# A post-norm decoder layer on eight cores: transfers in pieces, keys in plain fp32, the context's norms squared on VectorE and applied by a diagonal matmul

## The chip, the cores and the metric

The kernel runs on the 8 cores of one Trainium2 chip, the same program on each with its own inputs, without exchange between cores. The metric is the device time in microseconds (us) of the slowest core. The profile is one execution, and its page shows that execution's slowest core, core 3. Engines: PE is TensorE, DVE is VectorE, ACT is ScalarE, POOL is GpSimd, SP issues the transfers.

## What is computed

One decoder layer for x of 2 x 256 x 512 and a context of 2 x 512 x 512, all fp32:

```python
x = _layernorm(x + _L0_attn_ref(x, ...))          # causal self-attention, 32 heads of 16
x = _layernorm(x + _L0_xattn_ref(x, ctx_4096, ...))
x = _layernorm(x + _L0_ffn_ref(x, ...))           # int8-like quantized gate/up/down, I = 256
...
features_n = rmsnorm(features, fn_w)              # in _L0_xattn_ref: features is the context
Q = jnp.einsum('btd,fd->btf', text, Wq_w) + Wq_b
K = jnp.einsum('bsd,fd->bsf', features_n, Wk_w) + Wk_b
Q = rmsnorm(Q, qn_w)
K = rmsnorm(K, kn_w)
scores = jnp.einsum('btf,bsf->bts', Q, K) * scale
attended = jnp.einsum('bts,bsf->btf', jax.nn.softmax(scores, axis=-1), features_n)
```

## The kernel before

Each core takes 64 of the 512 query rows, four cores per batch. It works out the keys and values of self-attention for all 256 rows of its batch, and the cross keys for all 512 context rows. Contractions of 512 go in KC = 4 chunks of 128 (index k), outputs in 4 chunks (index c, d or f), the context's rows in ST = 4 tiles (index s), the self-attention rows in KT = 2 tiles (index t).

There is no scheduler. Each engine's program is written out by hand, and what orders the engines among each other are semaphores: `loaded[...]` for transfers, `done[...]` for results. So the order of work on an engine is the order of the lines in its block.

Three products (keys, values, cross keys) are made of rounded halves: `high(name, k)` on ScalarE copies a chunk of weights into fp32r (a format that the matmul takes in one pass), `low` on GpSimd or VectorE writes what the rounding left, and three matmuls (high by high, low by high, high by low) stand for one in fp32. Queries and most other matmuls take plain fp32.

What happens up to the point that matters, by name and line:

- SP (L195 to L211) issues everything on one queue: four transfers `first0` to `first3` (768 columns: 512 of `wk`, 256 of x), then `wq`, `cols`, `consts`, `wv`, `x_bo` (with the values' bias rows in it), `ctx` (into the tile `fn`), `xwk`, `wo`, `rows`, `xwq`, `gu`, `down`, all but the last ones whole.
- TensorE: 17 idle matmuls (L224); keys (L342), queries (L351), `scores(0)`, `scores(1)` (L236, L239); values (L369); after both values are evicted `turn_probs(0)`, `turn_probs(1)` (L248), `scores(2)`, `mix(0)` (L257, L267); `turn_context(0)`, `turn_context(1)` (L283), which are 128 x 128 transposes of `fn`; more of the same for the next chunks; then `cross_keys` (L304), between whose matmuls the rest of attention lies; then the output projection, the first norm, and a chain of small steps to the end.
- VectorE: low halves of x, `wk` and two chunks of `wv` (L693), evictions, `score_max` (L645), `values` (L670), then four passes of 128 x 512 that multiply `fn` by its norm `ctx_rms` (L730), `score_max(4)`, `score_max(5)`, `select_heads(0)`, `context_low` (L674).
- ScalarE: `high` and `copy` (L515), `exps` (L525), the four squares of the context with a running sum (L570), `rsqrt` (L511, L512), `turn` and `context_high` (L515), and `cross_keys(f)` (L542).
- GpSimd: constants, two low parts of `wv`, four of `xwk` (L840), `gu` scaled (L873), sums of squares (L885), `weigh_rows` (L878).

`cross_keys(0, ...)` on TensorE waits for all four `xwk` copies and for `context_low(2)`; `context_low(d)` waits for `context_high(d)`, and that for `turn_context(d)`. `mix(c)` waits for `turn(2c)`, `turn(2c + 1)` and, from c = 1, for `select_heads(c - 1)`.

## Time and profile before

| | |
|---|---|
| time, median of 3 runs | 89.07 us (88.19 to 90.17) |
| the profiled execution's own time | 88.23 us |
| its span, first to last instruction of core 3 | 86.3 us |
| spans of cores 0 to 7 | 85.4, 85.1, 84.9, 86.3, 84.8, 84.8, 85.1, 84.9 us |
| PE busy | 71.7 us (83%), 588 matmuls |
| DVE busy | 42.7 us (50%) |
| ACT busy | 38.0 us (44%) |
| POOL busy | 28.6 us (33%) |
| HBM read | 11.34 MB |
| chain that ended last | PE 49%, DVE 19%, DMA 13%, ACT 9%, issue 4% |

Busy shares are means over stages with different limits. PE's includes 13.0 us of matmuls on zeros that only keep its clock up. What counts is the chain of waits: from the last instruction back to what released it, step by step. Times below are from the span's start. A plain fp32 matmul shows as two records, so "x32" of L351 are 16 matmuls.

### The profile page before, as it was taken

The numbers are of one execution on the slowest core, as the hardware profiler recorded it, in microseconds if no ns is written. First come the engines' busy times: TensorE is split into PE (matmuls) and PEld (weight loads), VectorE is DVE, ScalarE is ACT, GpSimd is POOL, SyncE is SP. The second block draws the span as 40 slices with busy tenths as digits, with TensorE's granted clock in tenths as the row PEclk, the third lists the DMA queues.
The fourth block names the chain that finished last, engine by engine and source line by source line (L and its number), as shares of the span: only waits on it lengthen the run. The fifth ranks groups of instructions, "written<-read, shape, count | busy, mean of one in ns | idle before, by whom it ended". The sixth has DMA issues, their size and how long they took to land.

```text
span 86.3 us, 1556 instructions; the slowest of 8 cores (84.8 to 86.3 us)
## 1 busy us (share of the span) xinstructions
PE 71.7 (83%) x588; PEld 53.7 (62%) x588; DVE 42.7 (50%) x125; ACT 38.0 (44%) x102; POOL 28.6 (33%) x37
## 2 busy tenths in 40 slices
PE   5978968999896669959999999998989888897510
PEld 4667757977565368748767588656736765864210
DVE  0044444569846998593613134021333487574340
ACT  5145233088799649794365426336330202221020
POOL 5300003009801980299930892995000000000000
PEclk9999999999999965999999999999999999999998
DMA  1999999999999999930000000000000000000001
GB/s 31 306 226 281 281 310 307 330 342 304 368 360 331 370 329 326 328 147 2 0 0 8 0 0 0 0 0 0 0 0 8 0 0 0 0 0 0 0 0 61
DMA packets 2838, 11.55 MB, mean 134 GB/s; under 512 B 400, under 2 KB 656, under 8 KB 1936
## 3 DMA queue, kind: packets, MB, share of 16 engines
q1 hardware_dynamic: 2832, 11.47, 41.2%
q8 instruction: 4, 0.07, 0.3%
q14 instruction: 2, 0.02, 0.1%
HBM read 11.34 MB, written 0.13 MB: 133 GB/s over the span
## 4 chain that ended last, share of the span: by engine, by line
PE 49%; DVE 19%; DMA 13%; ACT 9%; issue 4%; SPq 2%; DVEq 0%; ACTq 0%
PE bank L304 14%; DMA wq_sb<-wq 13%; PE bank L351 4%; DVE fn_sb L730 4%; PE bank L283 3%; ACT junk_sb L570 3%; PE bank L248 3%; PE bank L453 2%; PE bank L478 2%; PE bank L435 2%; PE bank L236 2%; PE bank L319 2%; PE bank L413 2%; DVE wv_hl_sb L693 2%; ACT probs_sb L525 2%
## 5 line engine op out<-in xcount | busy, mean ns | idle before, releaser
L304 PE MATMUL bank<-fn_hl_sb,xwk_hl_sb 128*128 128x512 f32 x48 | 13.1, 408 | 0.9 <-issue 0.9
L224 PE MATMUL bank<-zeros_sb 128*128 128x256 bf16 x93 | 13.0, 295 | 0.9 <-DVE zeros_sb L696 0.9
L224 PEld LDWEIGHTS bank<-zeros_sb 128*128 128x128 bf16 x93 | 9.7, 111 | 3.1 <-DVE zeros_sb L696 0.9
L304 PEld LDWEIGHTS bank<-fn_hl_sb,xwk_hl_sb 128*128 128x128 f32 x48 | 8.4, 188 | 3.0 <-issue 1.5
L342 PE MATMUL bank<-x_hl_sb,wk_hl_sb 128*128 128x256 f32 x48 | 7.2, 299 | 1.9 <-ACT x_hl_sb L515 1.8
L840 POOL TENSOR_TENSOR xwk_hl_sb<-xwk_sb,xwk_hl_sb 128x512 fp32r<-128x512 f32 x4 | 5.5, 1400 | 8.6 <-ACT xwk_hl_sb L515 8.6
L342 PEld LDWEIGHTS bank<-x_hl_sb,wk_hl_sb 128*128 128x128 f32 x48 | 6.2, 189 | 3.0 <-ACT x_hl_sb L515 2.8
L525 ACT ACTIVATE probs_sb<-bank,neg_max_sb 128x128 f32<-128x128 f32 (+1 forms) x16 | 6.5, 416 | 2.7 <-DVE neg_max_sb L645 2.7
L369 PE MATMUL bank<-wv_hl_sb,x_hl_sb 128*128 128x512 f32 x24 | 6.2, 404 | 0.4 <-POOL wv_hl_sb L840 0.4
L511 ACT ACTIVATE st_sb<-st_sb 128x1 f32<-128x1 f32 x3 | 0.9, 295 | 11.5 <-DVE st_sb L685 11.5
L369 PEld LDWEIGHTS bank<-wv_hl_sb,x_hl_sb 128*128 128x128 f32 x24 | 4.3, 188 | 2.2 <-POOL wv_hl_sb L840 0.8
L703 DVE TENSOR_TENSOR x_hl_sb<-first_sb,x_hl_sb 128x256 fp32r<-128x256 f32 x4 | 1.7, 425 | 7.5 <-ACT x_hl_sb L515 7.5
L515 ACT ACTIVATE probs_t_sb<-bank 128x384 f32<-128x384 f32 x8 | 3.9, 490 | 3.4 <-PE bank L248 3.2
L645 DVE TENSOR_REDUCE neg_max_sb<-bank 128x1 f32<-128x128 f32 (+1 forms) x16 | 4.7, 347 | 1.5 <-PE bank L239 1.5
L873 POOL TENSOR_TENSOR first_sb<-first_sb,rows_sb 128x512 f32<-128x512 f32 x4 | 5.1, 1304 | 0.0
L515 ACT ACTIVATE wk_hl_sb<-first_sb 128x512 fp32r<-128x512 f32 x4 | 2.5, 631 | 5.8 <-DMA first_sb<-first 5.8
L878 POOL TENSOR_TENSOR fn_sb<-fn_sb,rows_sb 128x512 f32<-128x512 f32 x4 | 5.0, 1282 | 0.0
L248 PE MATMUL bank<-wide_sb,probs_sb 128*128 128x128 f32 x24 | 4.4, 314 | 0.8 <-DVE v_sb L670 0.8
L840 POOL TENSOR_TENSOR wv_hl_sb<-wv_sb,wv_hl_sb 128x512 fp32r<-128x512 f32 x2 | 3.3, 1688 | 4.1 <-ACT wv_hl_sb L515 4.1
L885 POOL TENSOR_TENSOR xk_sq_sb<-xk_sq_sb 128x512 f32<-128x512 f32 x2 | 2.6, 1277 | 5.6 <-ACT xk_sq_sb L542 5.6
L248 PEld LDWEIGHTS bank<-wide_sb,probs_sb 128*128 128x128 f32 x24 | 3.4, 163 | 1.6 <-DVE v_sb L670 1.2
L542 ACT ACTIVATE xk_sq_sb<-bank,cols_sb 128x512 f32<-128x512 f32 x4 | 2.7, 686 | 3.4 <-PE bank L304 3.4
(161 smaller groups left out, 131.2 us busy)
## 6 DMA issues: line engine op xcount, KB each, us to landing
first_sb<-first SPq DMA_DIRECT2D x4, 384.0 KB, 5.7
rows_sb<-rows SPq DMA_DIRECT2D x1, 1216.0 KB, 24.0
wq_sb<-wq SPq DMA_DIRECT2D x1, 1024.0 KB, 11.1
...
```

The source lines that it names most:

```text
L224: pe.matmul(dst[:, 0:2 * P], zeros[:].to_broadcast([P, P]), zeros[:].to_broadcast([P, 2 * P]), start=True, stop=True)
L248: ins = pe.transpose(t_bank[n % 2][:, k * P:(k + 1) * P], probs[:, n % 4, k * P:(k + 1) * P], ident)
L304: ins = pe.matmul(x_bank[f % 2][:], w_hl["xwk"][:, s, k, f * P:(f + 1) * P], fn_hl[:, m, k], start=(i == 0), stop=(i == len(steps) - 1))
L342: ins = pe.matmul(k_bank[c][:, 0:L], w_hl["wk"][:, s, k, c * P:(c + 1) * P], x_hl[:, m, k], start=(k, s, m) == (0, 0, 0), stop=(k, s) == ( ...
L351: ins = pe.matmul(q_bank[c][:, 0:TQ].rearrange("p (b t) -> p b t", b=KT), w["wq"][:, k, c * P:(c + 1) * P], own, start=(k == 0), stop=(k = ...
L369: ins = pe.matmul(v_bank[t][:], x_hl[:, s, k, t * P:(t + 1) * P], w_hl["wv"][:, m, k], start=(s, m, k) == (0, 0, 0), stop=(m, k) == (1, KC ...
L515: return act.activation(dst, src, ACT.Identity, **kw)
L525: ins = act.activation(probs[:, n % 4, place], s_bank[n][:, place], ACT.Exp, bias=neg_max[:, n, half:half + 1], accum_out=den[:, n, half:h ...
L645: ins = dve.tensor_reduce(neg_max[:, n, half:half + 1], s_bank[n][:, place], AX, ALU.max, negate=True)
L840: pool.tensor_tensor(w_hl[name][:, 1, k], w[name][:, k], f32(w_hl[name][:, 0, k]), ALU.subtract)\
L873: pool.tensor_tensor(w["gu"][:, k], w["gu"][:, k], s_gu_rows, ALU.mult).then_inc(done["gu_scaled"], 1)
L878: pool.tensor_tensor(fn[:, s], fn[:, s], fnw_rows, ALU.mult).then_inc(done["fn_w"], 1)
```

## The change

Transfers: `first3` comes as two pieces, x and the first half of the `wk` chunk (`first3_low`), then the rest (`first3_high`). `wq` comes as four pieces by output chunk, `wv` and the context as four each, all of 256 KB. `cols` is part of `consts` and comes behind `wq0`. The values' bias is a transfer of its own, `bv`, behind the context; `x_bo`, now half as long, comes behind `xwk`.

TensorE: keys are 16 plain fp32 matmuls on the tiles as loaded. Queries take chunk c as soon as `wq{c}` is there. Values go into other PSUM banks (5 and 2), high parts chunk by chunk as `wv{k}` is copied, `turn_probs` between them, low parts last; only `mix(0)` waits for the values' eviction. `turn_context` is no transpose any more but a plain fp32 matmul of `fn` by `rms_diag`, a diagonal matrix with the norms of that tile's rows; it stands ahead of `mix(0)`.

VectorE: no low parts of `wk` and `wv`; the context's squares are four `tensor_tensor_reduce` of 512 columns, behind the first four maxima; in place of the four passes over `fn` four diagonals of 128 columns.

ScalarE: no copies of `wk`, no squares; the copies of `xwk` stand behind `exps(5)`, and `exps(7)` ahead of `context_high(2)`.

GpSimd: all four low parts of `wv`; `fold` is made first; `weigh_rows` multiplies by `ctx_rms` as well, a second pass of 512 columns for each tile.

```diff
+            for k in range(KC - 1):
+                load(f"first{k}", first[:, k], a["first"][k])
+            load("first3_low", first[:, KC - 1, 0:D], a["first"][KC - 1][:, 0:D])
+            load("first3_high", first[:, KC - 1, D:D + L], a["first"][KC - 1][:, D:D + L])
+            load("wq0", w["wq"][:, 0], a["wq"][0])
+            load("consts", consts[:], a["consts"])
+            for c in range(1, KC):
+                load(f"wq{c}", w["wq"][:, c], a["wq"][c])
             for k in range(KC):
-                load(f"first{k}", first[:, k], a["first"][k])
-            load("wq", w["wq"][:], a["wq"])
...
+                load(f"wv{k}", w["wv"][:, k], a["wv"][k])
+            for s in range(ST):
+                load(f"ctx{s}", fn[:, s], a["ctx_rows"][s])
+            load("bv", bv_rows[:], a["bv"])
+            load("xwk", w["xwk"][:], a["xwk"])
             load("x_bo", x_bo[:], a["x_bo"])
-            load("ctx", fn[:], a["ctx_rows"])
-            load("xwk", w["xwk"][:], a["xwk"])
...
                 if d == 0:
-                    pe.wait_ge(done["fn"], ST)
                     pe.wait_ge(done["exp"], 4)
...
-                    ins = pe.transpose(x_bank[d % 2][:, s * P:(s + 1) * P], fn[:, s, d * P:(d + 1) * P], ident)
+                    if d == 0:
+                        pe.wait_ge(done["rms_diag"], s + 1)
+                    ins = pe.matmul(x_bank[d % 2][:, s * P:(s + 1) * P], fn[:, s, d * P:(d + 1) * P], rms_diag[:, s], start=True, stop=True)
...
+                pe.wait_ge(loaded[f"first{k}" if k < KC - 1 else "first3_low"], 16)
+                for c in range(KC):
+                    if (k, c) == (KC - 1, KC // 2):
+                        pe.wait_ge(loaded["first3_high"], 16)
+                    ins = pe.matmul(k_bank[c][:, 0:L], w["wk"][:, k, c * P:(c + 1) * P], x_t[:, k], start=(k == 0), stop=(k == KC - 1))
...
+            pe.wait_ge(done["x_lo"], KC)
+            high_values(0)
+            high_values(1)
             turn_probs(0)
+            high_values(2)
+            high_values(3)
             turn_probs(1)
+            low_values(0)
+            low_values(1)
             scores(2)
-            mix(0)
             turn_context(0)
             turn_context(1)
+            mix(0)
...
+            for s in range(ST):
+                dve.wait_ge(loaded[f"ctx{s}"], 16)
+                ins = dve.tensor_tensor_reduce(junk_dve[:], fn[:, s], fn[:, s], 1.0, 0.0, ALU.mult, ALU.add, ctx_ss[:, s:s + 1])
+                ins.then_inc(done["ctx_ss"], 1)
...
+            dve.wait_ge(done["rms"], 1)
+            dve.wait_ge(done["fold"], 1)
+            for s in range(ST):
+                dve.tensor_scalar(rms_diag[:, s], ident, ctx_rms[:, s:s + 1], None, ALU.mult).then_inc(done["rms_diag"], 1)
+            dve.wait_ge(loaded["bv"], 16)
             values(0)
             values(1)
...
             def weigh_rows(s):
+                own(pool.tensor_scalar(fn[:, s], fn[:, s], ctx_rms[:, s:s + 1], None, ALU.mult))
                 pool.tensor_tensor(fn[:, s], fn[:, s], fnw_rows, ALU.mult).then_inc(done["fn_w"], 1)
```

ScalarE's order from the context's norm to the third `context_high`. Before, with the squares (`junk_sb`) first; `xwk_hl_sb` is a copy of an `xwk` chunk, `probs_t_sb` a `turn`, each pair on `probs_sb` an `exps`, `fn_hl_sb` a `context_high`:

```order
L570 ACTIVATE junk_sb,ctx_ss_sb<-fn_sb 128x512 x4
L511 ACTIVATE ctx_log_sb<-ctx_ss_sb,st_sb 128x4
L512 ACTIVATE ctx_rms_sb<-ctx_log_sb 128x4
L515 ACTIVATE xwk_hl_sb<-xwk_sb 128x512
L515 ACTIVATE probs_t_sb<-bank 128x384
L515 ACTIVATE xwk_hl_sb<-xwk_sb 128x512
L515 ACTIVATE probs_t_sb<-bank 128x384
L515 ACTIVATE xwk_hl_sb<-xwk_sb 128x512
L525 ACTIVATE probs_sb,den_sb<-bank,neg_max_sb 128x128
L525 ACTIVATE probs_sb,den_sb<-bank,neg_max_sb 128x256
L515 ACTIVATE fn_hl_sb<-bank,cols_sb 128x512 x2
L515 ACTIVATE probs_t_sb<-bank 128x384 x2
```

Now, from the first `exps` behind the norm (`exps(4)`) to the third `context_high`:

```order
L543 ACTIVATE probs_sb,den_sb<-bank,neg_max_sb 128x256
L533 ACTIVATE fn_hl_sb<-bank,consts_sb 128x512
L543 ACTIVATE probs_sb,den_sb<-bank,neg_max_sb 128x128
L543 ACTIVATE probs_sb,den_sb<-bank,neg_max_sb 128x256
L533 ACTIVATE fn_hl_sb<-bank,consts_sb 128x512
L533 ACTIVATE xwk_hl_sb<-xwk_sb 128x512 x2
L533 ACTIVATE probs_t_sb<-bank 128x384 x2
L533 ACTIVATE xwk_hl_sb<-xwk_sb 128x512 x2
L543 ACTIVATE probs_sb,den_sb<-bank,neg_max_sb 128x128
L543 ACTIVATE probs_sb,den_sb<-bank,neg_max_sb 128x256
L543 ACTIVATE probs_sb,den_sb<-bank,neg_max_sb 128x128
L543 ACTIVATE probs_sb,den_sb<-bank,neg_max_sb 128x256
```

All four copies of `xwk` and a fourth `exps` stand between `exps(4)` and the third `context_high`, which is the row that follows; before, three of the copies stood ahead of `exps(4)` and the fourth `exps` behind.

VectorE's order behind the first maxima. Before (`rden_sb` and `shares_sb` are `shares_of`, `v_sb` is `values`, `neg_max_sb` is `score_max`):

```order
L651 RECIPROCAL rden_sb<-den_sb 128x4
L654 TENSOR_TENSOR shares_sb<-consts_sb,rden_sb 128x128
L670 TENSOR_TENSOR v_sb<-bank,x_bo_sb 128x512 x2
L730 TENSOR_SCALAR fn_sb<-fn_sb,ctx_rms_sb 128x512 x4
L645 TENSOR_REDUCE neg_max_sb<-bank 128x1 x4
```

Now, where the instruction printed as ISA is the square with its sum, and its second row the sum written out:

```order
L659 TENSOR_REDUCE neg_max_sb<-bank 128x1 x8
L727 ISA junk_dve_sb,ctx_ss_sb<-fn_sb 128x512
L727 ISA ctx_ss_sb 128x1
...
L665 RECIPROCAL rden_sb<-den_sb 128x4
L668 TENSOR_TENSOR shares_sb<-consts_sb,rden_sb 128x128
L737 TENSOR_SCALAR rms_diag_sb<-wide_sb,ctx_rms_sb 128x128 x4
L684 TENSOR_TENSOR v_sb<-bank,bv_rows_sb 128x512 x2
L659 TENSOR_REDUCE neg_max_sb<-bank 128x1 x4
```

The squares stand on VectorE behind the maxima of the first four score banks and ahead of the values' eviction, which now stands behind the diagonals.

## Rows read from the trace of the kernel before

**Rows 1.** Spans and granted TensorE clock of two cores.

```profile
core 3: 86.3 us, clock 0.976
...
core 5: 84.8 us, clock 0.996
```

**Rows 2.** Windows of core 3; behind the engines' busy times the granted clock.

```profile
core 3: us, PE busy (x) PEld busy (x) DVE busy (x) ACT busy (x) POOL busy (x), PEclk, DMA share, GB/s
...
31.00:32.00 1.00, 1.00 (x5) 1.00 (x6) 1.00 (x5) 0.51 (x3) 1.00 (x1) 0.51 0.95 350
...
34.00:35.00 1.00, 1.00 (x12) 0.80 (x12) 0.46 (x1) 0.85 (x5) 0.00 (x0) 0.78 1.02 354
```

**Rows 3.** Chain of waits, core 3: start, duration, what.

```profile
2.56 11.09 DMA wq_sb<-wq
...
13.70 3.79 PE bank L351 x32
...
26.66 0.31 ACT ctx_log_sb L511
...
27.23 3.71 DVE fn_sb L730 x4
...
38.35 1.62 PE bank L304 x6
...
46.98 0.43 PE bank L315 x2
...
50.54 2.87 PE bank L304 x12
```

**Rows 4.** Timeline, core 3: copies behind the first and last key transfer.

```profile
3.96 0.63 ACT L515 ACTIVATE wk_hl_sb<-first_sb 128x512 fp32r<-128x512 f32 x1 [1.96 <-DMA first_sb<-first]
...
10.63 0.63 ACT L515 ACTIVATE wk_hl_sb<-first_sb 128x512 fp32r<-128x512 f32 x1 [1.64 <-DMA first_sb<-first]
```

**Rows 5.** The page's slices of 2.16 us: what the DMA engines moved.

```profile
GB/s 31 306 226 281 281 310 307 330 342 304 368 360 331 370 329 326 328 147 2 0 0 8 0 0 0 0 0 0 0 0 8 0 0 0 0 0 0 0 0 61
```

**Rows 6.** Timeline, core 3: halves of `wv`, start of the values.

```profile
17.53 2.19 ACT L515 ACTIVATE wv_hl_sb<-wv_sb 128x512 fp32r<-128x512 f32 x4 [2.75 <-DMA wv_sb<-wv]
...
19.07 0.68 DVE L693 TENSOR_TENSOR wv_hl_sb<-wv_sb,wv_hl_sb 128x512 fp32r<-128x512 f32 x1
...
19.28 3.33 POOL L840 TENSOR_TENSOR wv_hl_sb<-wv_sb,wv_hl_sb 128x512 fp32r<-128x512 f32 x2 [4.08 <-ACT wv_hl_sb L515]
...
19.31 2.94 PE L369 MATMUL bank<-wv_hl_sb,x_hl_sb 128*128 128x512 f32 x11
...
20.20 1.26 DVE L693 TENSOR_TENSOR wv_hl_sb<-wv_sb,wv_hl_sb 128x512 fp32r<-128x512 f32 x1
```

**Rows 7.** Timeline, core 3: `exps(4)`, context transposes, first sum of squares.

```profile
31.49 0.37 ACT L525 ACTIVATE probs_sb<-bank,neg_max_sb 128x128 f32<-128x128 f32 x1 [1.98 <-DVE neg_max_sb L645]
...
36.04 1.09 PE L283 MATMUL bank<-wide_sb,fn_sb 128*128 128x128 f32 x8
...
47.85 1.27 POOL L885 TENSOR_TENSOR xk_sq_sb<-xk_sq_sb 128x512 f32<-128x512 f32 x1 [3.96 <-ACT xk_sq_sb L542]
```

**Rows 8.** Timeline, core 5: ScalarE from `exps(4)`, and TensorE's first `cross_keys`.

```profile
31.05 0.37 ACT L525 ACTIVATE probs_sb<-bank,neg_max_sb 128x128 f32<-128x128 f32 x1 [1.98 <-DVE neg_max_sb L645]
...
31.86 1.26 ACT L515 ACTIVATE fn_hl_sb<-bank,cols_sb 128x512 fp32r<-128x512 f32 x2
...
33.00 0.89 ACT L515 ACTIVATE probs_t_sb<-bank 128x384 f32<-128x384 f32 x2
...
35.21 0.69 ACT L515 ACTIVATE fn_hl_sb<-bank,cols_sb 128x512 fp32r<-128x512 f32 x1
...
36.79 1.39 PE L304 MATMUL bank<-fn_hl_sb,xwk_hl_sb 128*128 128x512 f32 x5 [0.85 <-issue]
```

**Rows 9.** By tile, core 3: instructions with ns min/median/max, first and last start.

```profile
L420 PE MATMUL bank<-xk_sq_sb,ones_d_sb x4: 379/379/379, 57.2 to 57.4; 128*64 128x256 f32 x4
...
L869 POOL TENSOR_SCALAR fold_sb<-twin_sb x1: 537/537/537, 38.3 to 38.3; 128x128 f32<-128x128 f32 x1
...
L878 POOL TENSOR_TENSOR fn_sb<-fn_sb,rows_sb x4: 1274/1282/1291, 49.1 to 55.8; 128x512 f32<-128x512 f32 x4
```

More of the change, by code:

```diff
@@ L566, in _ @@
             exps(3)
[L568 to L570 removed]
+            act.wait_ge(done["ctx_ss"], ST)
             rsqrt(ctx_rms[:], ctx_log[:], ctx_ss[:], 1.0 / D, eps_rms).then_inc(done["rms"], 1)
+            turn(0)
+            turn(1)
+            exps(4)
+            context_high(0)
+            exps(5)
+            context_high(1)
             act.wait_ge(loaded["xwk"], 16)
             high("xwk", 0)
[L574 removed]
             high("xwk", 1)
[L576 to L580 removed]
             turn(2)
             turn(3)
[L583 removed]
+            high("xwk", 2)
             high("xwk", 3)
+            exps(6)
+            exps(7)
             context_high(2)
[L586 removed]
             context_high(3)
@@ L589, in _ @@
             turn(5)
-            exps(7)
             turn(6)
@@ L845, in _ @@
                                    pattern=[[-1, P]], channel_multiplier=1))
+            own(pool.tensor_copy(wide[:, P:P + TQ], wide[:, 0:TQ]))
+            own(pool.tensor_tensor(twin[:], ident, swap, ALU.add))
+            pool.tensor_scalar(fold[:], twin[:], 0.5, None, ALU.mult).then_inc(done["fold"], 1)
             own(pool.memset(spread_b[:], 0.0))
@@ L865, in _ @@
                 low("xwk", k, "xwk_lo")
-            own(pool.tensor_copy(wide[:, P:P + TQ], wide[:, 0:TQ]))
-            own(pool.tensor_tensor(twin[:], ident, swap, ALU.add))
-            pool.tensor_scalar(fold[:], twin[:], 0.5, None, ALU.mult).then_inc(done["fold"], 1)
             pool.wait_ge(loaded["gu"], 16)
```

163 lines of the change are left out of this document (66 added, 97 removed).

## The prediction

> **What bounds the kernel now.** First the cores [rows 1]: the profiled span, 86.3 us, is that of core 3, while core 5 took 84.8. The windows of core 3 show why [rows 2]: from 31 us on TensorE was granted 0.51 of full speed, 1.2 GHz, after it had stood idle behind VectorE's passes over `fn`; the mean of 0.78 from 34 to 35 is that of a clock which comes back to 2.4 within that slice, so the low stretch is about 3.3 us. The page holds a good microsecond that belongs to the clock of one core, and I use core 5, at 0.996, for what an undisturbed core does [rows 8].
>
> Then the chain of waits [rows 3]. It has three parts. From 2.6 to 13.65 us it is the transfer of `wq`: the keys are done before it lands and TensorE waits. From 13.7 to 38.3 it changes engines all the time: queries, maxima, squares on ScalarE, and above all the four passes over `fn` on VectorE, 27.23 to 30.94, during which TensorE and ScalarE wait. From 38.35, where `cross_keys(0, ...)` begins, TensorE is full until 55.5, and the rest is a serial tail. The change touches nothing in the order of TensorE after that point. I call this point X: 38.35 on core 3, 36.79 on core 5, and from there to the span's end it is 47.95 us on core 3 and 48.0 on core 5. The whole question is what X becomes. I need one more point, T, where `exps(4)` starts on ScalarE: 31.49 on core 3 [rows 7], 31.05 on core 5.
>
> **Keys.** 48 matmuls over rounded halves go, 16 in plain fp32 come. A plain fp32 matmul of 256 columns is the `L315` one, 0.43 us [rows 3], so four are 1.7 us per quarter; the three terms took 1.80 per quarter. Equal in PE time. What goes is the copy of `wk` and the copy of `x` on ScalarE ahead of each quarter, 1.0 us. The last quarter landed at 10.63 [rows 4]; two or four matmuls behind it give 11.5 to 12.35. The first half comes in a piece of its own and earlier, so I take 11.7.
>
> **Queries.** `wq` took 3.03 us behind the last key piece, 0.76 per 256 KB. At this rate `wq0` lands at 11.4, `consts` (127 KB) at 11.8, `wq3` at 14.05. The 16 query matmuls are 3.79 us [rows 3], 0.95 per chunk: from 11.7 to 15.5, and the last piece is there 0.5 us before its chunk. They ended at 17.49: 2.0 us gained. The evictions of keys and queries follow `consts` and hide under them.
>
> **Scores, values.** Scores take 1.8 us as before (17.49 to 19.31, [rows 6]), so the values start at 17.3. 24 matmuls at 0.24 (12 in 2.87, [rows 3]) are 5.8, two `turn_probs` 0.7: 23.8. The low parts are all on GpSimd now, four at up to 1.7 us (two in 3.33, [rows 6]) from 15.6: 22.4 at the latest, and `low_values` asks for the last one at 22.7. If it were 1 us later, PE would be too. `scores(2)` no longer waits for the values' eviction and ends at 24.7.
>
> **Context.** VectorE is through its first pair of maxima 1.58 us after the queries (17.49 to 19.07, [rows 6]), three more take 0.5 each, the gap between the two `L693` rows: 18.6. `ctx0` has landed by then (wv3 at 17.3, then 0.8 a piece, `ctx3` 20.5). No row has this operation 512 wide. The nearest is the two-input `L693`: 0.68 alone, 1.26 beside GpSimd's `L840` [rows 6]. With 0.1 for the step semaphore: four squares are 3.1 at the low bound, 5.4 at the high one. Two run beside GpSimd's low parts, two after it, so 2.7 + 1.6, and 0.5 for the shares between: 23.4. All four at the long figure would make it 24.5, T 27.9 and the time 87.7; all at the short one are the first rival below. The Trainium skill, "GPSIMD Engine Reference", Specifications, says that GpSimd shares its SBUF interfaces with VectorE and that instructions with two SBUF inputs contend. By that rule every square that meets GpSimd is slowed; the trace agrees in the 1.26 row and not in the 0.68 row, two thirds of which lay beside GpSimd too.
>
> Logarithm and exponential on ScalarE take 0.55 (26.66 to 27.2, [rows 3]): 23.95. Four diagonals of 128 columns are a quarter of the four 512-wide passes, 3.71: 0.93 at most, since those ran beside GpSimd, and nothing at least; I take 0.9: 24.85. The first is there before `scores(2)` ends, so TensorE does not wait. Two evictions of values at 0.68, 26.2, and 0.55 from there to T, as from 30.94 to 31.49: T = 26.8, 4.7 us earlier than on core 3.
>
> **What is late next.** ScalarE. On core 5 [rows 8] it goes from T to X in 5.74 us. It had copied three of the four `xwk` quarters before T, while it waited, and had `exps(7)` behind X. Now between T and the last `context_high` that X needs stand four `exps` at 0.81, two `context_high` at 0.57, two `turn` at 0.45 (0.89 the pair), four `high("xwk")` at 0.53 (four in 2.19, [rows 6]): 3.2 + 1.1 + 0.9 + 2.1 = 7.4 (unrounded), and 1.58 from the third `context_high` (35.21) to X. So X = 26.8 + 7.4 + 1.6 = 35.8. T to X is 9.0 where it was 5.74: of the gain at T, 3.3 us are given back to ScalarE's longer list, and against core 5's X only 1.0 is left.
>
> The context turn by fp32 matmuls costs TensorE more: at most 0.24 each as with the queries, 1.9 for eight against 1.09 [rows 7]. The first two lie beside VectorE's work. The third must end by 34.2: `mix(1)` starts at 31.5 behind `turn(3)`, takes 0.8, the turn 0.95: 33.3. Hidden with 0.9 to spare. Without this cover it would be 0.8 us per pair.
>
> **GpSimd.** Each `weigh_rows` now has a second pass. `sum_squares(1)` starts at X + 9.5 (47.85, [rows 7]); with two row pairs and both sums the second sum ends at X + 14.6 + 2p, where p is the new pass. TensorE asks for it at X + 18.8 (`L420` at 57.2, [rows 9]). p is 0.54 at least (`fold`, a quarter as wide) and 2.15 at most (four times that); the 1.28 of `L878` lies between. Only at 2.1 does it touch. Nothing.
>
> **Sum.** 35.8 + 47.95 = 83.75. The clock: TensorE now idles about 2 us before `mix(1)`. At 1.2 GHz from there the mix and two turns double, 2.7 us more, of which the slack and ScalarE's list take most; I add 0.5: span 84.25. The profiled time was 88.23, 1.93 over its span: 86.2. The median shown is 89.07, 0.84 above the profiled time; I add half: 86.6.
>
> **Rivals.**
> *All cover holds.* Squares at the low bound end at 22.2; then `scores(2)`, over at 24.7, sets T at 25.25, X = 34.2, no slow clock: 82.15 + 1.93 + 0.4 = 84.5. For it: the 0.68 row. Against: GpSimd is busy from 15.6 to 22. 0.15.
>
> *The clock falls where TensorE has no gap.* The same 3.3 us at 1.2 GHz [rows 2] inside `cross_keys` cost 1.6 without cover: 83.75 + 1.6 + 1.93 + 0.4 = 87.7, and twice that 89.3. For it: an idle stretch did it on core 3, and the new one is longer and comes on every core. Against: core 5 had the same wait for the same four passes and kept 0.996 [rows 1]. 0.2.
>
> *Pieces land slowly, the case on the other side.* The key pieces of 384 KB landed 2.2 us apart (3.96 to 10.63, [rows 4]), 1.48 per 256 KB. If that is what a piece costs, `ctx3`, 12.5 pieces on, lands at 29.1. VectorE's queue stands at the squares, with `values` and the maxima behind them: T = 33.2, X = 42.2, 92.5 us. It passes 2% slower at 1.35 us per piece; I expect 0.76. Against: the DMA engines moved 226 to 306 GB/s in the page's slices of that time [rows 5], which is 256 KB in 0.9 to 1.2 us, so other transfers' bytes flowed between the landings and the pieces did not leave the engines idle. I give it 0.07. The Trainium skill, "DMA: Bandwidth & Descriptors", Bandwidth, advises batching transfers to 1 MiB or more for at least 75% of peak, which speaks against cutting `wq`, `wv` and the context; by that rule this rival would be the likely one.
>
> *The forecast*: ScalarE takes over, X at 35 to 37, 85.6 to 87.7: 0.5. The rest, 0.08, is something not seen, half of it slow: GpSimd's contention with the tail, low parts late.
>
> **Numbers.** About 2% is what a measurement tells from no change: 87.3 and 90.9. Faster: four fifths of the forecast and the first rival, 0.55. Slower: the pieces and a part of the rest, 0.09. Between: 0.36. The range takes the first rival's edge and most of the clock: 84.6 to 89.0.
>
> **What would show it.** Queries end at 15.5 (pieces wrong if after 16.5). The squares: two near 1.3, two near 0.75. T at 26.8. ScalarE without a gap from T for 7 us, then X at 35.8. The granted clock after 31 us, core by core. The chain of waits should have ScalarE where it had `fn`. X at 34 would say that I overcounted ScalarE; X above 38 that the change gained nothing.

## The result and the profile after

The changed kernel took 87.75 us, median of 20 runs, the kernel before 89.06, median of 20 runs beside them. The ratio is 0.9876, 95% interval 0.9843 to 0.9909: 1.2% faster, where the prediction said 86.6 us (2.8% faster) and a range of 84.6 to 89.0. The direction holds and the time lies in the range, but by the ratio more than half of the forecast gain did not arrive, and what did is less than the 2% that the prediction names as what a measurement tells from no change, though the interval leaves no change out. In some executions the cores of a die run at 0.82 of full clock throughout; the ratios, and averages of spans over executions, leave these out, and "undisturbed" below means an execution without them.

The spans of the profiled execution (87.76 us) come first, since they carry the verdict. [Rows 1] are their counterpart.

```profile
core 0: 83.3 us, clock 0.995
core 1: 84.0 us, clock 0.960
core 2: 83.5 us, clock 0.980
core 3: 84.7 us, clock 0.959
core 4: 84.3 us, clock 0.989
core 5: 83.9 us, clock 0.960
core 6: 85.0 us, clock 0.962
core 7: 83.7 us, clock 0.999
```

Before, one core stood out: 86.3 us, above seven of 84.8 to 85.4. Now the slowest is 85.0, and four cores show a mean clock of 0.96. The mean of the eight spans went from 85.16 to 84.05 us. The time is 2.8 us above the slowest span here, 1.93 before.

The timeline of core 0, a core with its clock at 1.00 in the middle stages (start us, us, engine, line, operation, out<-in, count, idle time ahead and what ended it); it answers to [rows 3, 6, 8]:

```profile
11.93 3.68 PE L358 MATMUL bank<-first_sb,wq_sb 128*128 128x64 f32 x32
...
15.43 5.46 POOL L850 TENSOR_TENSOR wv_hl_sb<-wv_sb,wv_hl_sb 128x512 fp32r<-128x512 f32 x4 [3.26 <-ACT wv_hl_sb L533]
...
17.44 2.13 PE L374 MATMUL bank<-wv_hl_sb,x_hl_sb 128*128 128x512 f32 x8
...
18.79 0.95 DVE L727 CUSTOM_DVE_ANT_0 junk_dve_sb<-fn_sb 128x512 f32<-128x512 f32 x1
...
22.63 0.69 DVE L727 CUSTOM_DVE_ANT_0 junk_dve_sb<-fn_sb 128x512 f32<-128x512 f32 x1
...
26.57 0.37 ACT L543 ACTIVATE probs_sb<-bank,neg_max_sb 128x128 f32<-128x128 f32 x1 [1.91 <-DVE neg_max_sb L659]
...
31.06 0.34 PE L267 MATMUL bank<-shares_sb,consts_sb 128*64 128x64 f32 x4 [1.56 <-DVE attn_sb L680]
...
33.71 1.33 ACT L533 ACTIVATE fn_hl_sb<-bank,consts_sb 128x512 fp32r<-128x512 f32 x2
...
35.35 1.64 PE L315 MATMUL bank<-fn_hl_sb,xwk_hl_sb 128*128 128x512 f32 x6 [1.10 <-issue]
```

The queries end at 15.6 (forecast 15.5). T, the start of `exps(4)`, is 26.57 (forecast 26.8). From T ScalarE runs without a gap to `context_high(2)` at 33.71, the second part of which ends at 35.0, and X, the first L315 matmul, is 35.35 (forecast 35.8). From X to the end it is 47.95 us, as before.

The same on core 6, the slowest:

```profile
12.59 3.82 PE L358 MATMUL bank<-first_sb,wq_sb 128*128 128x64 f32 x32
...
19.59 1.41 DVE L727 CUSTOM_DVE_ANT_0 junk_dve_sb<-fn_sb 128x512 f32<-128x512 f32 x1
...
21.04 1.66 DVE L727 CUSTOM_DVE_ANT_0 junk_dve_sb<-fn_sb 128x512 f32<-128x512 f32 x1
...
23.17 0.69 DVE L727 CUSTOM_DVE_ANT_0 junk_dve_sb<-fn_sb 128x512 f32<-128x512 f32 x1
...
25.20 0.87 DVE L737 TENSOR_SCALAR rms_diag_sb<-wide_sb,ctx_rms_sb 128x128 f32<-128x128 f32 x4 [0.19 <-ACT ctx_rms_sb L530]
...
32.32 0.34 PE L267 MATMUL bank<-shares_sb,consts_sb 128*64 128x64 f32 x4 [2.04 <-DVE attn_sb L680]
...
33.14 2.94 PE L294 MATMUL bank<-rms_diag_sb,fn_sb 128*128 128x128 f32 x16
...
36.62 1.56 PE L315 MATMUL bank<-fn_hl_sb,xwk_hl_sb 128*128 128x512 f32 x4
```

The queries begin 0.7 us later than on core 0 and end 0.8 later. The first two squares meet GpSimd's low parts and take 1.41 and 1.66 us; the others, behind GpSimd, 0.69. T is 27.83, 1.3 us later than on core 0: 0.8 of it was there before the squares, the rest is the first square, 1.41 in place of 0.95. What a square takes beside GpSimd depends on when it starts. Core 3, then core 7:

```profile
19.02 1.28 POOL L850 TENSOR_TENSOR wv_hl_sb<-wv_sb,wv_hl_sb 128x512 fp32r<-128x512 f32 x1
19.11 1.74 DVE L727 CUSTOM_DVE_ANT_0 junk_dve_sb<-fn_sb 128x512 f32<-128x512 f32 x1
...
19.48 0.68 DVE L727 CUSTOM_DVE_ANT_0 junk_dve_sb<-fn_sb 128x512 f32<-128x512 f32 x1
...
19.52 1.79 POOL L850 TENSOR_TENSOR wv_hl_sb<-wv_sb,wv_hl_sb 128x512 fp32r<-128x512 f32 x1
```

On core 3 the square starts 0.09 us behind a low part that still has 1.19 us to go, and takes 1.19 + 0.55 = 1.74. On core 7 it starts 0.04 ahead of one, lies wholly beside it, and takes 0.68; here the low part is the longer one, 1.79. So the two operations do not slow each other evenly: the one that starts second waits for the other. All 15 squares of this execution that start inside a low part take what is left of it plus 0.55 us.

TensorE idles 2.04 us ahead of `mix(1)` on core 6, and then its clock falls, as the windows say (columns as in [rows 2]):

```profile
33.00:34.00 1.00, 1.00 (x22) 0.91 (x11) 0.97 (x4) 1.00 (x5) 1.00 (x2) 1.00 1.02 337
34.00:35.00 1.00, 1.00 (x7) 1.00 (x6) 0.67 (x3) 1.00 (x7) 1.00 (x1) 0.54 0.99 299
35.00:36.00 1.00, 1.00 (x7) 1.00 (x6) 0.23 (x1) 0.74 (x3) 1.00 (x2) 0.50 0.96 315
36.00:37.00 1.00, 1.00 (x5) 0.72 (x4) 0.68 (x2) 0.88 (x2) 0.33 (x1) 0.50 0.96 326
```

0.50 of full speed is 1.2 GHz. The stretch lasts about 3.4 us on cores 1, 3, 5 and 6 and reaches into `cross_keys`; on cores 0, 2, 4 and 7 the clock stays at 1.00. The four slow cores have a mean span of 84.4 us, the others 83.7. The clock is about half of that difference: behind X the slow cores take 48.06 to 48.39 us and the others 47.91 to 47.95, and T to X is 8.78 to 8.99 against 8.78 to 8.80; the rest is that their T happens to be 0.3 us later. Core 6 is 0.9 us above the mean span: its T is 0.7 later than the mean, and the clock costs it 0.4.

The chain of waits of core 6 (start, duration, what), in place of the four `fn` passes of [rows 3]:

```profile
25.40 0.67 DVE rms_diag_sb L737 x3
26.07 1.20 DVE v_sb L684 x2
...
28.10 0.44 ACT probs_sb L543 x2
...
30.13 0.59 ACT fn_hl_sb L533
...
33.21 2.87 PE bank L294 x16
```

From the page, the transfers (packets, and GB/s in 40 slices as in [rows 5]) and the new pass on GpSimd:

```profile
GB/s 17 273 221 247 277 312 314 316 331 349 302 293 370 323 325 327 329 298 163 18 8 0 0 0 0 0 0 0 0 8 0 0 0 0 0 0 0 0 0 62
DMA packets 4278, 11.55 MB, mean 137 GB/s; under 512 B 432, under 2 KB 816, under 8 KB 3760
...
L888 POOL TENSOR_SCALAR fn_sb<-fn_sb,ctx_rms_sb 128x512 f32<-128x512 f32 x4 | 6.3, 1568 | 0.0
```

The last load lands at 40.6 us on average over the cores, 39.8 before, and nothing on the path waits for it. Of the context's pieces `ctx3` lands between 20.0 and 22.6 us (forecast 20.5), and on core 4 the second square waits 0.42 us for `ctx1`. The new pass takes 1.57 us; nobody waits for it either.

### The profile page after: what moved, and what is told of

It reads as the page before. It is cut to its first block, busy times and chain, and to the rows that moved or that the text cites. A ratio compares the mean times of both kernels' runs of the same rounds, so it can differ in the third digit from the quotient of the medians.

```text
span 84.3 us, 1561 instructions; the slowest of 8 cores (83.3 to 85.0 us)
## 1 busy us (share of the span) xinstructions
PE 71.9 (85%) x588; PEld 54.2 (64%) x588; DVE 38.4 (46%) x127; ACT 32.9 (39%) x90; POOL 36.5 (43%) x43
## 2 busy tenths in 40 slices
DMA packets 4278, 11.55 MB, mean 137 GB/s; under 512 B 432, under 2 KB 816, under 8 KB 3760
## 4 chain that ended last, share of the span: by engine, by line
PE 40%; DVE 18%; DMA 13%; SPq 10%; issue 8%; ACT 7%; DVEq 0%; ACTq 0%
PE bank L315 14%; DMA fn_sb<-ctx_rows 13%; SPq L198 10%; PE bank L471 3%; PE bank L294 2%; PE bank L496 2%; PE bank L453 2%; PE bank L431 2%; PE bank L330 2%; PE bank L277 2%; DVE junk_dve_sb L727 2%; PE bank L256 2%; ACT probs_sb L543 2%; DVE v_sb L684 1%; PE bank L514 1%
## 5 line engine op out<-in xcount | busy, mean ns | idle before, releaser
L315 PE MATMUL bank<-fn_hl_sb,xwk_hl_sb 128*128 128x512 f32 x48 | 13.0, 408 | 1.1 <-issue 1.1
L315 PEld LDWEIGHTS bank<-fn_hl_sb,xwk_hl_sb 128*128 128x128 f32 x48 | 8.4, 188 | 3.2 <-issue 1.7
L350 PE MATMUL bank<-first_sb 128*128 128x256 f32 x32 | 7.5, 389 | 0.1
L850 POOL TENSOR_TENSOR wv_hl_sb<-wv_sb,wv_hl_sb 128x512 fp32r<-128x512 f32 x4 | 5.5, 1402 | 3.7 <-ACT wv_hl_sb L533 3.7
L350 PEld LDWEIGHTS bank<-first_sb 128*128 128x128 f32 x32 | 5.8, 190 | 1.7 <-DMA first_sb<-first 1.0
L888 POOL TENSOR_SCALAR fn_sb<-fn_sb,ctx_rms_sb 128x512 f32<-128x512 f32 x4 | 6.3, 1568 | 0.0
L727 DVE CUSTOM_DVE_ANT_0 junk_dve_sb<-fn_sb 128x512 f32<-128x512 f32 x4 | 4.4, 1096 | 0.5 <-DMA fn_sb<-ctx_rows 0.4
L294 PE MATMUL bank<-rms_diag_sb,fn_sb 128*128 128x128 f32 x32 | 4.1, 280 | 0.2 <-DVE rms_diag_sb L737 0.2
L374 PE MATMUL bank<-wv_hl_sb,x_hl_sb 128*128 128x512 f32 x16 | 4.2, 406 | 0.0
L688 DVE SCALAR_TENSOR_TENSOR fn_hl_sb<-bank,consts_sb,fn_hl_sb 128x512 fp32r<-128x512 f32 x4 | 2.9, 749 | 2.7 <-ACT fn_hl_sb L533 2.7
L294 PEld LDWEIGHTS bank<-rms_diag_sb,fn_sb 128*128 128x128 f32 x32 | 3.7, 191 | 0.6 <-issue 0.5
L560 ACT ACTIVATE xk_sq_sb<-bank,consts_sb 128x512 f32<-128x512 f32 x4 | 2.8, 688 | 3.4 <-PE bank L315 3.4
```

The source lines that it names most:

```text
L294: ins = pe.matmul(x_bank[d % 2][:, s * P:(s + 1) * P], fn[:, s, d * P:(d + 1) * P], rms_diag[:, s], start=True, stop=True)
L315: ins = pe.matmul(x_bank[f % 2][:], w_hl["xwk"][:, s, k, f * P:(f + 1) * P], fn_hl[:, m, k], start=(i == 0), stop=(i == len(steps) - 1))
L350: ins = pe.matmul(k_bank[c][:, 0:L], w["wk"][:, k, c * P:(c + 1) * P], x_t[:, k], start=(k == 0), stop=(k == KC - 1))
L727: ins = dve.tensor_tensor_reduce(junk_dve[:], fn[:, s], fn[:, s], 1.0, 0.0, ALU.mult, ALU.add, ctx_ss[:, s:s + 1])
L850: pool.tensor_tensor(w_hl[name][:, 1, k], w[name][:, k], f32(w_hl[name][:, 0, k]), ALU.subtract)\
L888: own(pool.tensor_scalar(fn[:, s], fn[:, s], ctx_rms[:, s:s + 1], None, ALU.mult))
```

## The experiments

Two questions: what makes X, and where the 1.1 us between the forecast and the measured time are. I read X and T on every core of each profiled execution; a mean is over eight cores.

| kernel | mean T | mean X | T to X | latest X |
|---|---|---|---|---|
| before | 31.28 | 37.15 | 5.87 | 38.35 |
| changed | 27.15 | 35.97 | 8.82 | 36.67 |
| e1 `exps(7)` late | 26.94 | 35.19 | 8.25 | 36.13 |
| e3 idle filled | 26.89 | 35.67 | 8.79 | 36.12 |
| e5 both | 26.96 | 35.04 | 8.08 | 35.39 |
| e6 maxima first | 25.95 | 35.24 | 9.29 | 35.45 |
| e7 context undone | 28.83 | 37.61 | 8.79 | 37.98 |
| e8 changed again | 26.78 | 35.64 | 8.86 | 36.69 |
| e9 maxima, low parts first | 25.99 | 34.07 | 8.08 | 34.27 |

**e1_exps7_late.** Of the changed kernel:

```diff
             exps(6)
-            exps(7)
             context_high(2)
             context_high(3)
+            exps(7)
```

> The changed kernel with exps(7) behind context_high(3) on ScalarE, as it stood before the change. Theory A (ScalarE's list sets X, the start of cross_keys on TensorE): the third context_high comes 0.8 us earlier, X at 34.5 to 35.0 on cores at full clock instead of 35.4 to 36.4, time 0.6 to 0.8 us lower than the changed kernel's 87.75. Theory B (mix(1) behind select_heads(0), then the two fp32 context turns, set X, above all on cores with the slow stretch): X moves by less than 0.3 us there, time within 0.3 of 87.75.

Measured: one undisturbed execution, 86.47 us, spans 82.4 to 84.2. T to X is 8.25 us on average in place of 8.82, and 8.08 on core 2:

```profile
26.92 0.37 ACT L543 ACTIVATE probs_sb<-bank,neg_max_sb 128x128 f32<-128x128 f32 x1 [1.91 <-DVE neg_max_sb L659]
...
33.42 0.69 ACT L533 ACTIVATE fn_hl_sb<-bank,consts_sb 128x512 fp32r<-128x512 f32 x1
```

6.50 us from `exps(4)` to `context_high(2)` where the changed kernel has 7.14. ScalarE's list does set X. The saving is 0.64 us and not the 0.81 of an `exps`; TensorE is next in line, as a wait of 0.20 us for its turn (L294) ahead of `context_high(3)` shows. The time is 1.3 us below 87.75, more than the 0.6 to 0.8 expected: 0.8 of it is the mean span, the rest is what lies outside the spans, of which more below.

**e2_whole, e4_plain_keys_only.** The changed kernel with whole transfers, and the kernel before with nothing but the plain keys:

```diff
-            load("wq0", w["wq"][:, 0], a["wq"][0])
+            load("wq0", w["wq"][:], a["wq"])
...
-            for k in range(KC):
-                load(f"wv{k}", w["wv"][:, k], a["wv"][k])
-            for s in range(ST):
-                load(f"ctx{s}", fn[:, s], a["ctx_rows"][s])
+            load("wv0", w["wv"][:], a["wv"])
+            load("ctx0", fn[:], a["ctx_rows"])
```

```diff
-                for s, m in TERMS:
...
+                for c in range(KC):
+                    ins = pe.matmul(k_bank[c][:, 0:L], w["wk"][:, k, c * P:(c + 1) * P], x_t[:, k], start=(k == 0), stop=(k == KC - 1))
```

> The changed kernel with the key chunk 3, wq, wv and the context each as one transfer again, in the new order. If the pieces pay as in the sum: queries start 2 us later (at about 13.7 instead of 12.0 to 12.6) and end at 17.5, T 1.5 to 2 us later, time 89 or more. If the smaller packets cost bandwidth and give back what the pieces gain: xwk, x_bo and gu land 1 to 2 us earlier than with pieces, T less than 1 us later, time 88.0 to 88.5.

> The kernel before with plain fp32 keys alone (16 matmuls, no copies of wk). The keys end 0.5 to 1 us earlier, but queries still wait for wq at 13.3 to 13.7: time as before, within 0.3 us. If it is faster by more than 0.5 us, the load taken off ScalarE and VectorE was worth something by itself.

I take the cores that were not held at the low clock. e2: cores 0, 1, 2 and 7 have X at 38.12, 37.13, 38.66 and 38.47, 2.1 us later than the changed kernel's mean. Its core 0:

```profile
18.49 5.93 POOL L843 TENSOR_TENSOR wv_hl_sb<-wv_sb,wv_hl_sb 128x512 fp32r<-128x512 f32 x4 [2.90 <-ACT wv_hl_sb L526]
...
20.37 1.22 DVE L720 CUSTOM_DVE_ANT_0 junk_dve_sb<-fn_sb 128x512 f32<-128x512 f32 x1 [0.83 <-DMA fn_sb<-ctx_rows]
...
24.48 1.44 PE L374 MATMUL bank<-wv_hl_sb,x_hl_sb 128*128 128x512 f32 x5 [0.62 <-POOL wv_hl_sb L843]
```

The queries begin at 12.49, 0.6 us later than with pieces and not at the 13.7 expected (on average 13.08 on these four cores, 12.25 on the changed kernel's eight). The larger part comes behind them: whole `wv` lands later, GpSimd starts its low parts at 18.49 in place of 15.43, and three things follow: VectorE waits 0.83 us for the context, the squares and the shares between them lie beside GpSimd, and TensorE waits for the last low part. Its transfers, on the page:

```profile
GB/s 41 308 200 287 309 311 316 337 354 304 375 351 299 337 313 345 89 0 0 0 0 7 0 0 0 0 0 0 0 0 7 0 0 0 0 0 0 0 0 56
DMA packets 2838, 11.55 MB, mean 124 GB/s; under 512 B 272, under 2 KB 528, under 8 KB 1936
```

Pieces hardly slow the stream as a whole, and make its early parts usable sooner: the last load lands at 39.8 us on average here, at 40.6 with pieces and at 40.0 with pieces in e8. The Trainium skill, "DMA: Bandwidth & Descriptors", Bandwidth, advises transfers of 1 MiB or more; here, where a transfer lands 5 to 24 us after its issue and others are under way all that time, 256 KB pieces cost 0.2 to 0.8 us of 40 at the end of the stream and gained 2.1 us of X.

e4: X is 37.81 on core 0 (mean clock 0.997) and 38.03 on core 4 (0.976), before 37.15 on average: plain keys alone gain nothing in X. On core 0 TensorE then waits 0.70 us for `wq`.

**e3_filled_idle.**

```diff
             scores(3)
+            pe.wait_ge(done["exp"], 6)
+            pe.wait_ge(done["max"], 6)
+            keep_busy(12, bank[1])
             mix(1)
```

> The changed kernel with 12 matmuls of zeros (256 columns) between scores(3) and mix(1), on a PSUM bank that is free there. If the idle of 1.6 to 2.1 us before mix(1) is what drops the clock on four of eight cores: all cores stay near 1.00 between 32 and 38 us, X at 35.4 to 36.3 on all of them, slowest span 84.0 or below, time 0.3 to 0.6 lower. If the clock falls for another reason (the share of work over the whole stretch, or the second idle before cross_keys): slow stretches stay and the time does not move.

The windows of core 6 at the same place:

```profile
33.00:34.00 1.00, 1.00 (x11) 1.00 (x11) 0.59 (x3) 1.00 (x7) 1.00 (x2) 1.00 0.92 295
34.00:35.00 1.00, 0.44 (x5) 0.20 (x2) 0.31 (x1) 1.00 (x3) 1.00 (x2) 1.00 1.00 324
35.00:36.00 1.00, 0.46 (x2) 0.45 (x3) 1.00 (x2) 0.61 (x2) 0.24 (x1) 1.00 1.00 287
```

All eight cores keep a mean clock of 0.988 to 0.997. One execution could be chance, since e8, the changed kernel again, shows the low stretch on one core of eight only; but the mean clocks of all runs say the same. In the undisturbed profiles every core with such a stretch has a mean of 0.977 or less, and none of the others has. Of the 192 cores in 26 runs of the changed kernel that were not held at the low clock throughout, 70 have 0.977 or less; of the 60 in 10 runs of e3 and e5, none. So the idle time ahead of `mix(1)` is what brings the low clock.

It is not worth what the spans suggest. The slowest is 84.1 in place of 85.0, the mean 83.65 in place of 84.05, but 0.26 of these 0.40 us are an earlier T, which the filling behind it cannot have brought. The price can be read from the changed kernel's 15 undisturbed runs: cores with a mean of 0.977 or less take 84.29 us on average, the others 83.89, so 0.4 us; the slowest of the others takes 84.44 in the average run, the slowest of all 84.80. (Before, a core with a low stretch took 86.5 and the others 85.2, over 64 runs.) The time of e3's one undisturbed execution is 87.06 us, 2.96 above the slowest span: the clock is not the whole answer.

**e5_late_and_filled, e6_maxima_first, e8_changed_again.** e5 has both edits above; e6 adds on VectorE:

```diff
-            values(0)
-            values(1)
             score_max(4)
             score_max(5)
+            values(0)
+            values(1)
+            select_heads(0)
             context_low(0)
             context_low(1)
-            select_heads(0)
```

> The changed kernel with exps(7) behind context_high(3) on ScalarE and TensorE's idle stretch ahead of mix(1) filled with matmuls whose result nobody reads. Theory of the step ScalarE list: the first context_high of column 2 starts 6.5 us after exps(4) instead of 7.14, so every core's first L315 matmul comes 0.65 us sooner (at about 35.3 in place of 35.97 on average). Theory of the slow stretch: no core shows a granted clock near 0.5 between 32 and 38 us, which takes another 0.4 us off the mean span. Together a mean span near 83.0 and, if the time is the mean span plus 3.6 us in every kernel (changed kernel 3.62, kernel before 3.55), 86.6 us. Rival, time is the slowest core's span plus the 1.93 us of the profiled execution: slowest span about 83.6, so 85.5 us. Rival, ScalarE is not what binds there: no change, 87.7 us.

> The same, and on VectorE score_max(4) and (5) ahead of the values' additions, and select_heads(0) ahead of context_low(0) and (1). Theory: exps(4) on ScalarE waits 1.9 us for the maxima (from 24.66 to 26.57 on core 0 of the changed kernel), and the two additions ahead of them are 1.28 us; so exps(4) starts 1.2 us sooner, at about 26.0 on average, the list on ScalarE behind it keeps its length, and the first L315 matmul starts near 34.2: mean span 82 us, time 85.5 us. Rival: mix(0), which gets its values 1.1 us later, and what follows it on TensorE take the place of the maxima, and the first L315 matmul stays at 35.3: 86.6 us.

> The changed kernel itself, for the comparison on this chip. Theory (time is the mean span plus 3.6): the time less the mean span stays within 3.3 to 3.9 us, while the time less the slowest core's span is 2.5 to 3.4 us. Rival (something outside the spans grew with the change, such as the start of the cores): the kernel before shows less than 3.3 us between its time and its mean span.

Ratios to the kernel before: e5 0.978 (0.968 to 0.988), e6 0.973 (0.965 to 0.981), the changed kernel 0.982 (0.974 to 0.990). e5 meets its expected span (82.9 on average over its undisturbed runs). Its theory that the time is the mean span plus 3.6 us did not last: the difference is 3.3 in e8, 2.8 in e9 below. In e6 T comes at 25.95 as expected, and X does not follow, as its core 0 shows:

```profile
30.04 1.51 PE L232 MATMUL bank<-zeros_sb 128*128 128x256 bf16 x12
...
33.43 0.69 ACT L536 ACTIVATE fn_hl_sb<-bank,consts_sb 128x512 fp32r<-128x512 f32 x1 [1.21 <-PE bank L294]
```

The filling matmuls, harmless in e5, now stand on the path: ScalarE waits 1.21 us for the turn behind them. The rival, that TensorE takes over, was right.

**e9_maxima_low_first** takes the filling out and moves the low parts on VectorE:

```diff
             score_max(7)
+            context_low(2)
+            context_low(3)
             shares_of(2)
             select_heads(1)
-            context_low(2)
-            context_low(3)
```

> The changed kernel with exps(7) behind context_high(3), the maxima 4 and 5 ahead of the values, select_heads(0) ahead of the low parts, and now context_low(2) and (3) ahead of shares_of(2) and select_heads(1), without the filling matmuls. In e6_maxima_first exps(4) came 1.2 us sooner but ScalarE then waited 1.21 us for TensorE's turn of column 2, which stood behind 1.51 us of filling matmuls. Theory: with those gone, mix(1) starts at 30.1 instead of 31.5 on core 0, the turn of column 2 is there when exps(6) ends at 32.2, and the first L315 matmul starts at 33.8: mean span 82, time 85.2 us. Rival: VectorE's list (maxima, four low parts) binds and the first L315 matmul stays at 35.0; time 86.4 us. The slow stretch may come back on a core where TensorE stands idle for over 1 us.

Core 0:

```profile
30.31 0.34 PE L267 MATMUL bank<-shares_sb,consts_sb 128*64 128x64 f32 x4
...
32.49 0.69 ACT L533 ACTIVATE fn_hl_sb<-bank,consts_sb 128x512 fp32r<-128x512 f32 x1
...
34.06 1.63 PE L315 MATMUL bank<-fn_hl_sb,xwk_hl_sb 128*128 128x512 f32 x6 [0.39 <-issue]
```

`mix(1)` starts at 30.31, ScalarE has no wait ahead of `context_high(2)`, X is 34.07 on average (expected 33.8), TensorE has no idle stretch over 0.6 us there, and no core's clock falls. The ratio is 0.966 (0.959 to 0.972): it beats both kernels, the changed one (e8, on the same chip) by 1.7 us of mean span, 82.0 against 83.7.

**e7_context_undone, e11_context_undone_again.** Of the changed kernel:

```diff
+            for s in range(ST):
+                act.wait_ge(loaded[f"ctx{s}"], 16)
+                own(act.activation(junk[:], fn[:, s], ACT.Square, accum_out=ctx_ss[:, s:s + 1]))
...
-                dve.tensor_scalar(rms_diag[:, s], ident, ctx_rms[:, s:s + 1], None, ALU.mult).then_inc(done["rms_diag"], 1)
+                dve.tensor_scalar(fn[:, s], fn[:, s], ctx_rms[:, s:s + 1], None, ALU.mult).then_inc(done["rms_diag"], 1)
...
-                own(pool.tensor_scalar(fn[:, s], fn[:, s], ctx_rms[:, s:s + 1], None, ALU.mult))
```

> The changed kernel with the context's norms as they were: four squares on ScalarE behind exps(3), the rows scaled on VectorE, plain transposes, and no second scaling on GpSimd. Theory: the squares add 4 x 0.7 us to ScalarE's list but fall into its wait of 2 us ahead of the norms and the one ahead of exps(4); the four scalings on VectorE (0.68 each, undisturbed) take the place of four squares of 1.1 on average, and stand ahead of the values and of score_max(4), 1.9 us longer than the diagonals. So exps(4) comes at 28 to 28.5 instead of 27.15 on average, and the first L315 matmul at 37.0: the context part of the change is worth about 1 us. Rival: the context part is worth nothing, as VectorE only does other work; first L315 matmul at 35.97 on average.

> The changed kernel with its context part undone, again and timed. Theory A: without the tensor_tensor_reduce of multiply and add the least excess of the time over the slowest span is 1.75 to 1.85 us although transfers are in pieces and there are as many semaphores; theory B: 2.13 or more, and 1.81 was one odd run. Its mean span was 85.68 us against 84.0 of the changed kernel, so the context part is worth 1.6 us of span: time 88.2 us.

X is 37.61 on average: the context part is worth 1.6 us of X, more than the 1.0 expected. The ratio of e11 to the kernel before is 1.011 (1.006 to 1.016). And the time is only 1.78 to 1.82 us above the slowest span, in all six runs of the two. That leads to the second question.

**The time outside the spans.** I call the time less the slowest core's span the excess. It can be read from every run, whatever its clock:

| kernels | runs | least | median |
|---|---|---|---|
| before | 70 | 1.73 | 2.03 |
| e4, before with plain keys | 4 | 1.80 | 1.80 |
| e10, before with one more sum | 12 | 1.79 | 2.08 |
| e16, before with GpSimd's scaling | 12 | 1.75 | 2.01 |
| e7, e11, changed, context undone | 6 | 1.78 | 1.81 |
| changed (with e8) | 26 | 2.13 | 2.71 |
| e1, e2, e3, e5, e6, e13, e14 | 35 | 2.12 | 2.47 |
| e9, e17 | 12 | 2.09 | 2.32 |
| e12, changed without second scaling | 5 | 1.79 | 2.14 |
| e15, e18, e9 with it on ScalarE | 14 | 1.88 | 2.07 |

> The kernel before, with one more instruction pair on VectorE in its idle time ahead of the last shares: a memset of 256 zeros a row and a tensor_tensor_reduce (multiply, add) of them, which nobody reads. In all runs so far the time exceeds the slowest core's span by at least 1.74 us for the kernel before (19 runs) and by at least 2.13 for the changed kernel and those made from it (46 runs), but by 1.81 in the single run of the changed kernel with its context part undone. Theory A: the tensor_tensor_reduce with multiply and add, a second program of VectorE beside the one with maximum, costs 0.4 us outside the span; so the least excess here is 2.1 or more, and the median time is 0.4 us above before. Theory B: the excess comes from something else (semaphores, transfers in pieces): least excess 1.75 to 1.8, time as before.

e10 adds `own(dve.tensor_tensor_reduce(...))` with multiply and add ahead of `shares_of(3)`. Its least excess is 1.79 and its ratio 1.003 (0.997 to 1.009): theory A fell. e2, with whole transfers, has 2.12, so pieces are not it either. Three runs then took one piece of the context part each:

> The changed kernel without GpSimd's second scaling of the context rows (their norms are left out of the values of the cross attention; 4 x 1.57 us of GpSimd between 46 and 56 us). If this scaling is what adds 0.35 us outside the spans, the time exceeds the slowest span by 1.75 to 1.85 us in its closest run; if not, by 2.13 or more. The spans stay: mean 84.0 us.

> The changed kernel with the four squares on ScalarE behind exps(3), the diagonals, matmuls and second scaling kept. If the squares on VectorE add the 0.35 us outside the spans, the closest run exceeds the slowest span by 1.75 to 1.85 us; if not, by 2.13 or more. Spans: the squares end on ScalarE at about 21.2 + 4 x 0.7 = 24.0, the norms at 24.6, 0.9 us later than on core 0 of the changed kernel, and VectorE is free of 4.1 us of squares, so the maxima come when scores(2) and the values allow; mean span 84 to 85 us.

> The changed kernel with plain transposes of the context rows in place of the matmuls by the diagonals, which are still made but not read (the norms are left out of the keys of the cross attention). If the matmuls by the diagonals add the 0.35 us outside the spans, the closest run exceeds the slowest span by 1.75 to 1.85 us; if not, by 2.13 or more. Spans: a transpose of 128 x 128 takes as long as the matmul or 0.07 us less, 16 of them 1 us at most; mean span 83.5 to 84.

e12 and e14 leave the norms out of a product, so their results are other numbers. Nearly all cores ran at 0.82 in the three, so their spans say nothing about those expected. The least excess is 1.79 in e12, 2.38 in e13, 2.15 in e14. That pointed at GpSimd's second scaling.

```diff
+            for s in range(ST):
+                copy(fn[:, s], fn[:, s], scale=ctx_rms[:, s:s + 1]).then_inc(done["fn_scaled"], 1)
...
-                own(pool.tensor_scalar(fn[:, s], fn[:, s], ctx_rms[:, s:s + 1], None, ALU.mult))
+                pool.wait_ge(done["fn_scaled"], s + 1)
```

> e9_maxima_low_first with the second scaling of the context rows as four copies with a scale on ScalarE behind its second pair of key copies, where it stands idle for 2.71 us (four copies of 512 columns at 0.57 us are 2.3 us). Theory A (GpSimd's scaling by a column of scalars costs outside the span): spans as in e9, mean 82.0 and slowest 82.4 us; the time exceeds the slowest span by 1.75 to 1.85 us at least, on average 2.0, and is 84.3 us. Theory B (something else of the context part): least excess 2.13, average 2.45 and more, and 84.8 us.

> The kernel before with GpSimd's scaling of the context rows by the column of norms added in the place that it has in the changed kernel, written to a place that nobody reads (4 x 1.57 us). Theory A: least excess of the time over the slowest span 2.1 us or more in place of 1.73, average 2.6 in place of 2.06, the spans as before, so 0.4 to 0.6 us more than the kernel before. Theory B: least excess 1.73 to 1.8 and the time as before.

> e9_maxima_low_first again, beside e15 on one chip. If the scaling on GpSimd matters outside the spans in this program: excess over the slowest span 2.13 or more in every run, 2.5 on average; if it was the chip: the same excess as e18. Mean span 82.0 us, time 84.7 us.

> e15_scaling_on_scalar again. If the scaling on GpSimd matters: excess from 1.85 us, 2.05 on average, time 84.5 us; if it was the chip: as e17. Mean span 82.2 us.

e15 has a ratio of 0.960 (0.953 to 0.968), spans as e9 and excesses from 1.88 us. e16 has 1.75 at least, no more than the kernel before, though its ratio is 1.009 (1.003 to 1.015), through longer spans. Side by side e17 ran at 2.09 to 2.93, e18 at 1.98 to 3.22. So: in 19 runs of the context part without GpSimd's scaling, 10 lie below 2.09; in 73 runs with it, none does. But taking the scaling out does not bring the excess down to the kernel before's 1.73, e18, which is e15's kernel, has a run at 3.22, and e16 shows that adding the scaling to the kernel before does nothing to it. So the scaling takes part in the excess together with something else of the changed kernel; the mechanism stays open, and the profile has no row outside the span.

## Why the prediction missed

**Keys, queries, values: right on the quick cores, half a microsecond short on the others.** The queries were to start at 11.7 and end at 15.5. They start at 11.85 to 12.62 by core, 12.25 on average, and end at 15.6 on core 0 and 16.4 on core 6, because the keys end later there; values from 17.44 on core 0.

**Squares: right in the sum, wrong in how they meet GpSimd.** Forecast 1.36 twice and 0.78 twice. Measured 1.41, 1.66, 0.69, 0.69 on core 6; the first is 0.68 on core 7, 0.95 on core 0 and 1.74 on core 3. I took 1.26 from [rows 6] as the price of a neighbour. It is not a price but a wait: that operation started at 20.20, when GpSimd's first low part had 0.72 us to go, and 0.72 + 0.54 is 1.26. The 0.68 row of the same group had started 0.2 us ahead of GpSimd, and was not slowed. The Trainium skill, "GPSIMD Engine Reference", Specifications, says that VectorE and GpSimd share SBUF interfaces; the trace agrees that they meet, in the 1.74 and in the 1.26. By chance of the start the first square differs by 1.1 us between cores. With the later queries this spreads T from 26.57 to 27.83. The mean is 27.15, forecast 26.8.

**ScalarE is late next: right.** T to X forecast 9.0, measured 8.82; e1 shortens the list and X follows. Mean X 35.97, forecast 35.8. Before, without core 3, it was 36.98: a gain of 1.0, as the text gave against core 5.

**The turn by fp32 matmuls, GpSimd: right in time.** Eight took 2.05 us at full clock, a little over the 1.9 taken as the most, and 2.94 on core 6. The new pass is 1.57, between its bounds, and hidden.

**The slowest core: the first step that failed.** "35.8 + 47.95 = 83.75 ... I add 0.5: span 84.25." This is a typical core's sum plus the clock's price, and it was put for the slowest of eight. For a typical core it is good: the cores at full clock in the middle take 83.89 us on average over 15 runs. The 0.5 for the clock is good too: 0.4 measured. What was put at nothing is how far the slowest of eight lies from a typical core. In the profile that is T: 27.83 on core 6 and 27.68 on core 3 against the 26.8 of the sum. Core 6's span is 26.8 + 1.03 (T) + 9.0 - 0.21 (list) + 47.95 + 0.40 (clock) = 84.97. Over 15 runs the slowest span is 84.80, 0.55 above the forecast; without the clock it would be about 84.4. The rival that the clock falls where TensorE has no gap is half true: the stretch reached into `cross_keys`, but cost 0.1 to 0.5 us there, not 1.6 or more.

**The term around the span: the second, and about as large.** "The profiled time was 88.23, 1.93 over its span: 86.2", plus half of 0.84. The kernel before has 1.73 at least and 2.03 in the median, so 1.93 was fair; that the change would leave it alone was assumed, without a row. The changed kernel has 2.71 in the median, 2.87 on average over the 15 runs. With that the miss closes: 84.80 + 2.87 = 87.67 us, measured 87.75; forecast 84.25 + 1.93 + 0.42 = 86.6. Of 1.07 us, 0.55 are the span and 0.52 lie outside it.

Seen as a gain it looks different, and this is what the ratio measures. The slowest span of the kernel before is 86.8 us on average over 64 undisturbed runs, 0.5 more than the 86.3 of its profile, so both kernels' slowest spans lie 0.5 above those in the sum. In spans the change gained the 2.0 us that were forecast, 86.8 to 84.8. The 0.8 us that are missing went outside the spans, where the excess rose from 2.1 to 2.9 on average; and 0.4 us of the forecast gain never had a source, as the sum added half of 0.84 for the changed kernel where the kernel before has the whole.

**Pieces land slowly: it did not happen, as the experiment shows.** Pieces are worth 2.1 us of X, the context part 1.6, plain keys nothing alone. Undoing either of the first two costs more than the 1.2 us of mean X that the whole change gained, since the change also made ScalarE's stretch from T to X 2.95 us longer (5.87 to 8.82).
